# The early slot's store behind the loop of slots, and the first slot's transposes ahead of the early third layer

## The edit

In the GpSimd program the store of the early slot's result, with the wait for its place and for its drain, is moved from before the loop of slots to behind the last slot's store. The wait for that store's landing moves from there to behind the loop of units. In the TensorE program the four transposes of the first slot's rows are moved from between the third and fourth part of the early third layer to ahead of all four parts.

```diff
@@ gpsimd
             pool.dma_start(xu[:], xs[bass.ds(block * P, P), :]).then_inc(ux_ld, 16)
-            pool.wait_ge(early_ok, 1)
-            place = pool.value_load(early_at[0:1, 0:1], min_val=HALVES, max_val=2 * SLOTS0)
-            pool.wait_ge(y_used, HALVES)
-            pool.dma_start(ys[bass.ds(place * P, SLOT), :].rearrange("(t p) d -> p t d", p=P), early.y).then_inc(early.y_st, 16)
             pool.wait_ge(meta_ok, 4)
             with pool.Fori(0, E0) as e:
...
             pool.wait_ge(y_used, HALVES * n1 + HALVES)
             pool.dma_start(result_in_front_of(n1), yo).then_inc(y_st, 16)
-            pool.wait_ge(early.y_st, 16)
+            pool.wait_ge(early_ok, 1)
+            place = pool.value_load(early_at[0:1, 0:1], min_val=HALVES, max_val=2 * SLOTS0)
+            pool.wait_ge(y_used, HALVES)
+            pool.dma_start(ys[bass.ds(place * P, SLOT), :].rearrange("(t p) d -> p t d", p=P), early.y).then_inc(early.y_st, 16)
             units = unit_count(pool)
...
                 pool.dma_start(ys[bass.ds(place * P, P), :], yu).then_inc(yu_st, 16)
+            pool.wait_ge(early.y_st, 16)
@@ tensor
             pe.wait_ge(meta_ok, 4)
-            early.third_layer(pe, range(M2 - 1))
             transpose_slot(0)
-            early.third_layer(pe, range(M2 - 1, M2))
+            early.third_layer(pe, range(M2))
```

## The program it belongs to

```python
def _L0_ffn_ref(hidden_states, Wr, br, W1, b1, W2, b2, W3, b3):
    x = hidden_states.reshape(-1, d)                  # 2048 x 256
    router_logits = x @ Wr + br
    expert_mask = one_hot(argmax(router_logits, -1), 8)
    for e in range(8):
        h = gelu(x @ W1[e] + b1[e])                   # 256 -> 1024
        h = gelu(h @ W2[e] + b2[e])                   # 1024 -> 512
        out = out + expert_mask[:, e:e+1] * (h @ W3[e] + b3[e])   # 512 -> 256
x = x + tanh(g_xattn[0]) * attention_0(layernorm(x), ctx)
x = x + tanh(g_ffn[0])   * _L0_ffn_ref(layernorm(x), ...)
x = x + tanh(g_xattn[1]) * attention_1(layernorm(x), ctx)
x = x + tanh(g_ffn[1])   * ffn_1(layernorm(x), ...)
```

## The kernel as it stood

| | before |
|---|---|
| time, median of 3 (range) | 739.36 us (738.27 to 739.67) |
| the profiled execution: its own time, its span | 741.3 us, 739.8 us |
| granted TensorE clock, mean over the span | 0.943 |
| TensorE matmul busy | 635.2 us (86%) |
| VectorE, ScalarE, GpSimd busy | 448.9, 304.0, 221.3 us |
| TensorE busy in 130 to 141 us, 141 to 146, 146 to 160 | 10.09 of 11, 0.10 of 5, 13.90 of 14 us |
| granted clock in the same stretches | 1.00, 0.68, 0.87 |

### Its profile

The page is one execution under the profiler, slowest core; times in us unless marked ns, Lnnn a source line. Parts: engine busy times, 40 slices in busy tenths (PEclk is TensorE's granted clock), DMA queues, the critical chain, the costliest instruction groups (busy, mean ns, idle before and its releaser), DMA issues. The chain is left out here.

```text
span 739.8 us, 14237 instructions
## 1 busy us (share of the span) xinstructions
PE 635.2 (86%) x4633; PEld 577.8 (78%) x4634; DVE 448.9 (61%) x1167; ACT 304.0 (41%) x538; POOL 221.3 (30%) x344
## 2 busy tenths in 40 slices
PE   3889899699999998997366676879978899999996
PEld 3566678698998998997345464668978799999996
DVE  5955556657447544002687888966557864646565
ACT  7633351444335432434745345264314242424322
POOL 7451335100001000102646664760007400111162
PEclk9999899899999999999579889999988999999999
DMA  7999923845006730794310010000026200101134
GB/s 263 417 415 418 354 103 132 283 141 206 32 14 212 282 137 25 260 307 140 125 47 1 15 43 0 1 1 1 1 75 253 79 30 28 58 28 57 43 91 137
DMA packets 24569, 97.21 MB, mean 131 GB/s; under 512 B 5281, under 2 KB 9634, under 8 KB 18290
## 3 DMA queue, kind: packets, MB, share of 16 engines
q1 hardware_dynamic: 17522, 75.96, 27.7%
q0 software_dynamic: 7008, 20.77, 9.0%
HBM read 58.18 MB, written 44.83 MB: 139 GB/s over the span
## 5 line engine op out<-in xcount | busy, mean ns | idle before, releaser
L2301 ACT ACTIVATE vz<-psum,fb 128x256 f32<-128x256 f32 x112 | 52.5, 476 | 101.0 <-PE psum L53 100.6
L1825 ACT ACTIVATE e_h<-psum,e_be 128x256 f32<-128x256 f32 x84 | 39.1, 474 | 87.0 <-PE psum L53 66.0
L1910 DVE CAST e_h_hi<-e_h 128x256 fp32r<-128x256 f32 x84 | 25.1, 298 | 56.8 <-ACT e_h L1825 56.7
L2350 DVE TENSOR_TENSOR f_h_lo<-vz,f_h_hi 128x256 fp32r<-128x256 f32 x112 | 47.6, 425 | 3.8
L51 PE MATMUL psum<-e_h_hi,e_w_hi 128*128 128x256 f32 x168 | 47.7, 284 | 0.0
L53 PE MATMUL psum<-e_h_hi,e_w_lo 128*128 128x256 f32 x168 | 47.1, 280 | 0.0
L52 PE MATMUL psum<-e_h_lo,e_w_hi 128*128 128x256 f32 x168 | 47.1, 280 | 0.0
L952 POOL TENSOR_TENSOR s_sc<-s_sc,s_top 128x1024 f32<-128x1024 f32 x16 | 30.5, 1904 | 47.0 <-DVE s_top L1126 47.0
L51 PE MATMUL psum<-kz_hi,s_qT_hi 128*128 128x256 f32 (+1 forms) x80 | 31.1, 389 | 14.9 <-DVE s_sc L1120 11.9
L53 PE MATMUL psum<-f_gT_hi,f_w_lo 128*128 128x256 f32 x144 | 40.2, 279 | 0.0
L51 PE MATMUL psum<-f_gT_hi,f_w_hi 128*128 128x256 f32 x144 | 40.2, 279 | 0.0
(11 more groups left out here) (505 smaller groups left out, 2279.2 us busy)
## 6 DMA issues: line engine op xcount, KB each, us to landing
xs<-zeros SPq DMA_DIRECT2D x18, 1024.0 KB, 17.0
w_raw<-in_W SPq DMA_DIRECT2D x18, 1024.0 KB, 5.5
ys<-zeros SPq DMA_DIRECT2D x6, 1024.0 KB, 24.5
ys<-x_norm POOLq DMA_DIRECT2D x18, 256.0 KB, 2.5
w_raw<-in_W SPq DMA_DIRECT2D x8, 512.0 KB, 5.4
x_norm<-in_W SPq DMA_DIRECT2D x4, 1024.0 KB, 6.5
f_w_lo<-fw SPq DMA_DIRECT2D x6, 512.0 KB, 6.7
x_norm<-xs POOLq DMA_DIRECT2D x10, 256.0 KB, 3.0
```

What stands on the lines that cost most here:

```text
L1825: nc.scalar.activation(h32[:, m % RING], ps[:, HIDDEN_BANKS[m % RING], 0:SLOT], ACT.Gelu, bias=be[:, m:m + 1]).then_inc(gelu_ok, 1)
L1910: nc.vector.tensor_copy(h_hi[:, m], h32[:, m % RING]).then_inc(hh_ok, 1)
L2301: nc.scalar.activation(h32[:, m % RING], ps[:, HIDDEN_BANKS[m % RING], 0:SLOT], ACT.Relu, bias=b1[:, f * MH + m:f * MH + m + 1]).then_inc( ...
L2350: nc.vector.tensor_tensor(h_lo[:, m], h32[:, m % RING], f32(h_hi[:, m]), ALU.subtract).then_inc(hl_ok, 1)
```

## Expected

TensorE was taken to set the time where the change acts. The terms -5.1 - 0.9 - 0.2 + 1.8 = -4.4 us gave 735.0 us, between 732.7 and 737.8.

## Timing with the edit

Change in run time: -0.39%.

In 20 executions each, the changed kernel takes 739.51 us (733.19 to 743.14) and the kernel before 742.05 us (738.27 to 744.46). The ratio is 0.9961, with a 95% interval of 0.9943 to 0.9979: faster by 0.39%, or 2.9 us (1.6 to 4.2 us). The 20 of the kernel before contain the three earlier ones with the median of 739.36 us; the 17 others have a median of 742.38 us, and 739.51 over 742.38 is the ratio given.

A forecast was written before the change was run, and what follows sets the result against it.

The forecast's parts named there:

- the earlier split of the first slot's rows: At the first slot of the experts phase: splitting its rows earlier gains some 0.2 us more.
- the gap: TensorE's 5.07 us wait at the second slot's transposes, ended by a gather's DMA; claimed to go, -5.1 us.
- I count on -0.9: Slow matmuls behind the second slot's transposes, 416 against 281 ns: 0.9 of about 1.5 us gained, a VectorE weight split limiting it.
- the wait for the second unit's rows: Where the units begin: the early store ahead of that gather makes TensorE wait about 1.8 us, a loss.
- The later phases only start earlier: Behind the experts phase: later phases merely shift earlier, so the sum of -4.4 us carries to the whole time.
- The rival: Second slot's gather meets weight loads, most of the gap stays, units pay 2 us or more: 740.5 us; no separate chance given.

## Looking back

### Why the prediction was right in its mechanism and wrong in its size

**The main cause is the one that was named.** The early slot's store stood in the GpSimd program ahead of the second slot's gather, and waited there for the early result's drain. With the store moved behind the loop the gather was issued at 133.26 instead of 139.14, and TensorE's wait of 4.9 to 5.4 us for the second slot's rows is gone. With the store moved and the transposes left alone it is gone as well, and the experts phase, from the early slot's last gelu to the next phase's first gather, takes 215.3 us instead of 219.6 to 219.7. With the transposes moved alone it takes 219.1 us and a wait of 3.8 us stays. The whole change takes 215.1 to 215.3 us.

**The step that put the time outside the range is the one it starts from.** The forecast took 4.4 us off 739.36 us, the median of three executions. In the 17 later executions, timed beside the change, the same kernel had a median of 742.38 us, 3.0 us more, and all 20 ran from 738.27 to 744.46 us. With the gain that was measured and the start that was assumed the time would have been 736.5 us, inside the range; with the gain that was forecast and the start that was measured, 738.0 us, just outside it. The range left no room for this.

**The sum for the phase came out, -4.4 forecast and -4.5 measured, but two of its terms did not, and that their errors cancel was luck.** From before to after:
- From the early slot's last gelu to the first slot's first gelu: 5.69 to 4.87 us, so -0.8 where -0.2 was forecast for the earlier split of the first slot's rows.
- From there to the second slot's transposes: 9.93 to 4.69 us, so -5.2, where -5.1 was forecast for the gap.
- From those transposes to the first gelu of the next layer: 5.22 to 5.10 us, so -0.1. The step "I count on -0.9" for slow matmuls failed here. The matmuls did get faster (317 instead of 416 ns), but the weight split held TensorE until 144.94, 3.84 us after the transposes at 141.10, where about 3.0 us (140.8 to 143.8) had been counted on. The moved transposes explain this: they pull the first slot forward on TensorE and ScalarE, but not on VectorE, whose program goes on to the first slot only behind the end of the early third layer, and that end is not pulled forward. From the early slot's last gelu to VectorE's first split it is 6.63 us in both kernels; after the first slot's first gelu the split thus starts 1.76 us instead of 0.94. What was gained in front was lost here. With the store moved and the transposes left alone the two terms are 0.0 and -0.8 us (5.69 and 4.46 us), and the stretch is the same.
- Where the units begin: the wait for the second unit's rows is 1.31 us where 1.8 was forecast, and the rest of the phase, from the first unit's split to the next phase, grew from 57.58 to 59.24 us, by 1.7. With the store issued behind that gather the wait is gone, this part takes 57.9 us and the whole phase 213.9 us.

VectorE's first split of the first slot's rows, before and then after, and TensorE's wait for the weight split, after:

```profile
136.91 0.29 DVE L1910 CAST e_h_hi<-e_h 128x256 fp32r<-128x256 f32 x1 [1.47 <-ACT e_h L1825]
```

```profile
138.17 0.47 DVE L1910 CAST e_h_hi<-e_h 128x256 fp32r<-128x256 f32 x1 [1.51 <-ACT e_h L1825]
...
144.94 1.22 PE L2101 MATMUL psum<-e_h_hi,e_w_lo 128*128 128x256 f32 x8 [0.64 <-DVE e_w_lo L1918]
```

The agreement to 0.1 us should not be taken for the forecast's precision. A kernel in which only the wait for the store's landing was moved took 221.4 us for the phase, 1.7 us more than the kernel before, and the cause was not found.

**For the whole kernel the step "The later phases only start earlier" failed.** The forecast carried the phase's -4.4 us over to the whole time; the ratio of 0.9961 gives -2.9 us (-1.6 to -4.2). The parts outside the phase, whose instructions are the same, do not keep their length. The part behind it took 387.9 to 389.9 us in three profiles of the kernel before and 384.3 to 388.3 us in three of the changed one. Ahead of it, from 114 to 130 us, the changed kernel took 17.5 us instead of 16.0 in the first profile, where the granted clock averaged 0.81 instead of 1.00 over 113 to 122 us. That loss would about fill the difference between 4.5 and 2.9 us, but the profiles do not bear it out as the cause: with it, the three profiled executions of the changed kernel are still 6.0 us shorter in the mean than the three of the kernel before. Where the median execution loses the rest stays open. Moving only the landing wait shows the same slower clock with the store left in place, so the store's new place does not bring it, and why some kernels had it in every profile and others in none was not found.

**The rival, that the earlier gather would still land late, did not come about, by a small margin.** The gather was issued at 133.26, 2 us later than the forecast 131.3, took 7.05 us and landed 0.8 us before TensorE was ready for its rows, and by the same margin in the two other profiles of the changed kernel. With the transposes left alone the margin was 0.3 us.

### What to carry to other kernels

In a program that issues its transfers in order, look for a store that waits on a result in front of a load that could go earlier: the load's lateness shows as a wait at its consumer, far from the store. When such a store is moved, look at what now stands behind it: here it met a gather of the units that had no slack and took 1.3 us of the gain back, and one place further down TensorE did not wait for it. A gain forecast for one stretch is best judged between two events of that stretch: three profiles of one kernel agreed there within 0.2 us, where the whole time moved by several microseconds from execution to execution. A kernel that should have had the same stretch still differed by 1.7 us, so a control is needed there too. And a forecast of an absolute time needs a starting time from more than three executions: this one was 3.0 us low.

### What the runs showed of the hardware that was not expected

The granted clock fell at 114 to 115.5 us in six profiles of ten, at or just behind the same 1.4 us wait of TensorE. In the others the same wait was followed by full clock (2.4 GHz). TensorE's timing in the few microseconds ahead was the same to 0.1 us: in one profile of the kernel before the light matmuls ahead of the wait begin at 110.74 and the matmuls behind it at 114.10, in that of the kernel with the store issued behind the second unit's gather at 110.76 and 114.13, both have an earlier fall at 81 us, and only the second has the fall at 115. A fall cost 1.56 us (17.54 against 15.98 us), and 2.8 to 2.9 us where it lasted longer (mean clock 0.62). Three profiles of one and the same changed kernel also had earlier falls in different places, from 60 us in one, from 81 us in another, from 39 and 87 us in the third.

The Trainium skill, "TensorE: Matmul & The Clock Gate", Part 1, says that the monitor behind the clock runs free of the kernel's start, so that the same program meets it at different points. The differing places of the earlier falls agree with that; that the fall at 114 us was in all six profiles of kernels in which the wait for the early store's landing was moved, and in none of the four others, is not explained by it.
